# Context attention in pairs of heads, with the attend and output steps one slot later

## The diff under test

- Queries are projected, squared, rotated, turned and split in pairs of heads (512 columns in one instruction where it was 256), in a whole bank each. The squares go to SBUF in one ScalarE instruction, and a VectorE reduction sums them.
- The causal mask is no longer added by a TensorE matmul of 128x128. VectorE adds it while it takes the row maximum, and leaves the masked scores in SBUF; the exponential reads them there.
- Both normalisations of the probabilities are on ScalarE; VectorE had the wider of them.
- Keys are turned into the bank of query pair 0. In a slot, head k-1 is multiplied with the values and head k-2 is projected out; it was k and k-1. Keys and the first query pair are projected up to two groups ahead.
- Of a group's four weight pieces, GpSimd makes the high half of two; ScalarE made all four. Each piece has its own load semaphore.

```diff
-            def score(n, j): ...
-                done(pe, s["exp"], 2 * k)
                 done(pe, s["max"], 2 * k)
-                for t, diagonal, spans in ((0, 0, ((0, 64, 128), (128, 0, 64))), (1, 384, ((192, 0, 320),))):
-                    nc.tensor.matmul(bank(2, diagonal, diagonal + P), m.ident_bf[:], m.causal_bf[:],
-                                     start=True, stop=False, skip_group_check=True)
+                for t, keys in enumerate((((0, 0, 192),), ((192, 128, 192), (384, 0, 128)))):
...
             # TensorE, one slot
+            def slots(n):
+                more, beyond = n + 1 < N, n + 2 < N
                 for j in range(4):
+                    k = 4 * n + j
+                    if more or j < 3:
+                        score((k + 1) // 4, (k + 1) % 4)
                     prob_turn(n, j)
+                    if j == 0 and more:
+                        kv_project(n + 1, 1)
+                        q_project(n + 1, 1, 0)
+                    if j == 1 and more:
+                        q_project(n + 1, 1, 1)
                         k_turn(n + 1)
+                        q_turn(n + 1, 0)
+                    if j == 2 and beyond:
+                        kv_project(n + 2, 0)
+                        q_project(n + 2, 0, 0)
+                    if j == 3 and beyond:
+                        q_project(n + 2, 0, 1)
+                    if j == 3 and more:
+                        q_turn(n + 1, 1)
+                    if k >= 1:
+                        attend((k - 1) // 4, (k - 1) % 4)
+                    if k >= 2:
+                        out_project((k - 2) // 4, (k - 2) % 4)
...
             # ScalarE
-                for t in range(2):
-                    last = nc.scalar.activation(junk[t], q_rows[j % 2][:, P * t:P * t + P], ACT.Square,
-                                                scale=MEAN_SQ, accum_out=rq[:, j, t:t + 1])
+                nc.scalar.activation(squares[jp], q_rows[jp], ACT.Square, scale=MEAN_SQ).then_inc(s["sq"], 1)
...
-                nc.scalar.activation(m.prob[:, j % 2, 0:192], m.prob[:, j % 2, 0:192], ACT.Copy,
-                                     scale=m.inv_sum[:, j % 2, 0:1]).then_inc(s["norm0"], 1)
+                for t, (a0, a1) in enumerate(halves_of_scores):
+                    nc.scalar.activation(m.prob[:, j % 2, a0:a1], m.prob[:, j % 2, a0:a1], ACT.Copy,
+                                         scale=m.inv_sum[:, j % 2, t:t + 1]).then_inc(s["norm"], 1)
...
+            def slots(n):   # ScalarE
+                    if k >= 2:
+                        out_hi((k - 2) // 4, (k - 2) % 4)
+                    if j == 0:
+                        q_hi(n, 1)
+                    if j == 2 and more:
+                        q_hi(n + 1, 0)
+                    if j == 2 and n >= 1:
+                        group_out(n - 1)
+                    if j == 3 and beyond:
+                        k_squares(n + 2)
                     prob_hi(n, j)
+                    if more or j < 3:
+                        exponent((k + 1) // 4, (k + 1) % 4)
+                    if j == 0 and more:
+                        v_hi(n + 1)
+                    if j == 1 and more:
+                        k_hi(n + 1)
+                    if j == 2 and more:
+                        q_squares(n + 1, 1)
+                    if j == 3 and beyond:
+                        q_squares(n + 2, 0)
+                    if more or j < 3:
+                        prob_norm((k + 1) // 4, (k + 1) % 4)
+                    if j % 2:
+                        piece_hi(n, j)
...
             # VectorE
+            def q_sum(n, jp):
+                nc.vector.tensor_reduce(sums, squares[jp].rearrange("p (t h d) -> p t h d", t=2, h=2), AX.X,
+                                        ALU.add).then_inc(s["sqs"], 1)
...
             def row_max(n, j):
-                for t, (a0, a1) in enumerate(((0, 192), (192, 512))):
-                    nc.vector.tensor_reduce(m.neg_max[:, j % 2, t:t + 1], bank(2, a0, a1), AX.X, ALU.max,
-                                            negate=True).then_inc(s["max"], 1)
+                nc.vector.memset(m.max_gate[:], 0.0)
+                for t, (a0, a1) in enumerate(halves_of_scores):
+                    nc.vector.tensor_tensor_reduce(m.prob[:, j % 2, a0:a1], bank(2, a0, a1), m.mask[:, a0:a1], 1.0, -3e38,
+                                                   ALU.add, ALU.max,
+                                                   m.neg_max[:, j % 2, t:t + 1]).then_inc(s["max"], 1)
...
             def row_inv(n, j):
                 nc.vector.reciprocal(m.inv_sum[:, j % 2], m.row_sum[:, j % 2]).then_inc(s["inv"], 1)
-                nc.vector.tensor_scalar(m.prob[:, j % 2, 192:512], m.prob[:, j % 2, 192:512],
-                                        m.inv_sum[:, j % 2, 1:2], None, ALU.mult, ALU.add,
-                                        accum_out=m.norm_sum[:, j % 2, 0:1]).then_inc(s["norm1"], 1)
...
+            def slots(n):   # VectorE
+                    if more or j < 3:
+                        row_max((k + 1) // 4, (k + 1) % 4)
+                    if k >= 2:
+                        out_lo((k - 2) // 4, (k - 2) % 4)
+                    if j == 0:
+                        q_lo(n, 1)
+                    if j == 1 and more:
+                        v_lo(n + 1)
+                    if j == 2 and more:
+                        q_lo(n + 1, 0)
+                    if j == 3 and more:
+                        q_sum(n + 1, 1)
+                    if more or j < 3:
+                        row_inv((k + 1) // 4, (k + 1) % 4)
                     prob_lo(n, j)
+                    if j == 0 and more:
+                        q_rope(n + 1, 0)
+                    if j == 1 and more:
                         k_lo(n + 1)
+                        q_sum(n + 1, 0)
+                    if j == 2 and more:
+                        q_rope(n + 1, 1)
+                    if j == 3 and beyond:
+                        k_rows(n + 2)
...
             # GpSimd, split_piece
                 nc.gpsimd.tensor_tensor(full, w, scale, ALU.mult).then_inc(s["wfull"], 1)
+                if j % 2 == 0:
+                    nc.gpsimd.tensor_tensor(hi, w, scale, ALU.mult).then_inc(s["whi_pool"], 1)
```

More of the change, by code:

```diff
@@ L791, in layer1_ctx_attention @@
     ps_kv = bank(6, 0, 384).rearrange("p (t d) -> p t d", t=3)
-    q_rows = [bank(0, 0, 256), bank(4, 0, 256)]
+    q_rows = [bank(0), bank(4)]
     ps_pT = bank(3)
+    ps_kT = bank(0, 0, 320)
     ps_o = bank(7, 0, 256)
+    s_mask = sem("x1_mask")
+    halves_of_scores = ((0, 192), (192, 512))
     kc = m.rope_a[:].rearrange("p a b c -> p (a b c)")
@@ L830, in load @@
             def load(n):
[L831 to L834, removed]
+                for i, k in enumerate(("wq", "wk", "wv", "wo")):
+                    done(sp, s["wlo"], 4 * n + i - 3)
+                    if i < 3:
+                        sp.dma_start(m.piece[:, i].rearrange("p (c d) -> p c d", c=C),
+                                     wf[k][:, :, bass.ds(n * HD, HD)]).then_inc(s[f"load{i}"], 16)
+                    else:
+                        sp.dma_start(m.piece[:, 3], wf_o[:, n]).then_inc(s[f"load{i}"], 16)
             load(0)
-            sp.wait_ge(s_tab, 7)
+            sp.wait_ge(s_tab, 10)
             at = CONST_AT["cos"][0]
@@ L851, in kv_project @@
                 if part == 0:
[L852 to L853 removed]
+                    done(pe, s["vlo"], 3 * n)
                 else:
@@ L887, in q_turn @@
[L887 to L893, removed]
+                pe.wait_ge(s["ra"], 2 * n + 1)
+                pe.wait_ge(s["rb"], 2 * n + 1)
+                nc.tensor.transpose(ps_kT[:, 0:128], k_a[:, 1], m.ident)
+                nc.tensor.transpose(ps_kT[:, 128:192], k_a[0:64, 0], m.ident[0:64, 0:64])
@@ new lines, in k_turn, with q_project @@
+                last = nc.tensor.transpose(ps_kT[:, 192:320], k_a[:, 2], m.ident)
+                last.then_inc(s["kT"], 1)
+            def q_project(n, jp, t):
+                b, h = n // G, (n % G) * G + 2 * jp
+                kp = 2 * n + jp
+                if t == 0:
+                    done(pe, s["ra"], kp - 1)
+                    done(pe, s["rb"], kp - 1)
+                    if jp == 0:
+                        done(pe, s["khi"], n)
+                        done(pe, s["klo"], n)
+                for c in range(C):
+                    for i, (a, w) in enumerate(PASSES):
+                        last = nc.tensor.matmul(q_rows[jp][:, 256 * t:256 * t + 256],
+                                                hT[:, a, c, bass.ds(b * S + t * P, P)],
+                                                m.w_xq[:, w, c, bass.ds(h * HD, 2 * HD)],
+                                                start=(c == 0 and i == 0), stop=(c == C - 1 and i == 2))
+                if t == 1:
+                    last.then_inc(s["q"], 1)
@@ L894, in q_turn @@
+            def q_turn(n, jp):
+                kp = 2 * n + jp
+                pe.wait_ge(s["rope"], kp + 1)
```

(121 more changed lines are left out.)

197 lines of the change are left out of this document (63 added, 134 removed).

## What the kernel has to compute

```python
q = rms_norm((x @ wq).reshape(B, L, 16, 128), q_norm_w)
k = rms_norm((x @ wk).reshape(B, L, 4, 128), k_norm_w)
v = (x @ wv).reshape(B, L, 4, 128)
k_ctx = rms_norm((h_ctx_kv @ wk_ctx).reshape(B, T, 4, 128), k_norm_w)
v_ctx = (h_ctx_kv @ wv_ctx).reshape(B, T, 4, 128)
q = q * cos + rotate_half(q) * sin
k = k * cos + rotate_half(k) * sin
k_full, v_full = concatenate of context and own, each repeated for 4 query heads
scores = einsum('blhd,bmhd->bhlm', q, k_full) / sqrt(128) + causal mask over the own keys
out = einsum('bhlm,bmhd->blhd', softmax(scores), v_full) @ wo
```

## The kernel as it stood

| what | before |
|---|---|
| median time of three runs | 792.66 us |
| the profiled execution's own time, and its span | 791.24 us, 789.5 us |
| the scores' matmuls of the context loop (L912), first and last start | 85.7 and 404.2 us |
| busy in the span: PE, DVE, ACT, POOL | 84%, 85%, 72%, 66% |
| mean granted TensorE clock | 0.941 |

### Its profile

The page is one execution under the profiler, slowest core; times in us unless marked ns, Lnnn a source line. Parts: engine busy times, 40 slices in busy tenths (PEclk is TensorE's granted clock), DMA queues, the critical chain, the costliest instruction groups (busy, mean ns, idle before and its releaser), DMA issues. The chain is left out here.

```text
span 789.5 us, 20418 instructions
## 1 busy us (share of the span) xinstructions
PE 660.8 (84%) x6581; PEld 548.0 (69%) x6581; DVE 669.5 (85%) x1984; ACT 569.2 (72%) x1719; POOL 519.1 (66%) x672
## 2 busy tenths in 40 slices
PE   3535799998999999999865699999999999983697
PEld 1424677777777777777744588888888888872365
DVE  5988688888888888888857899999999999976687
ACT  6942588888788888888853487888888888873632
POOL 2671467777677777777754778778778778784323
PEclk9755899999999999999998899999999999997889
DMA  8401011000000001101002000000000000000000
GB/s 310 133 0 46 3 29 29 29 29 27 16 25 25 23 29 29 29 29 29 28 28 15 1 15 9 8 8 9 8 15 8 9 8 8 9 8 27 1 27 28
DMA packets 36487, 22.64 MB, mean 29 GB/s; under 512 B 10912, under 2 KB 34592, under 8 KB 36128
## 3 DMA queue, kind: packets, MB, share of 16 engines
q1 hardware_dynamic: 36384, 21.35, 9.4%
HBM read 20.29 MB, written 1.05 MB: 27 GB/s over the span
## 5 line engine op out<-in xcount | busy, mean ns | idle before, releaser
L1626 DVE SCALAR_TENSOR_TENSOR rope_b<-ps,w_xkv,const 64x256 f32<-64x256 f32 x256 | 123.8, 483 | 8.2
L1724 POOL TENSOR_TENSOR qkT<-rope_a,qkT 128x512 f16<-128x512 f32 x64 | 74.2, 1159 | 54.8 <-ACT qkT L1544 54.8
L1435 PE MATMUL ps<-hT,w_fqkv 128*128 128x256 f16 x768 | 94.9, 274 | 4.2 <-DVE rope_b L1626 2.7
L1717 POOL TENSOR_TENSOR rope_a<-rope_a,rope_b 128x512 f32<-128x512 f32 x64 | 81.8, 1278 | 13.0 <-DVE rope_b L1626 13.0
L1435 PEld LDWEIGHTS ps<-hT,w_fqkv 128*128 128x128 f16 x768 | 75.4, 98 | 13.4 <-issue 3.2
L1048 ACT ACTIVATE prob<-ps,exp_bias,small 128x192 f32<-128x192 f32 (+1 forms) x128 | 71.2, 561 | 15.4 <-DVE exp_bias L1189 13.4
L1298 POOL TENSOR_TENSOR rope_b<-rope_b 128x256 f32<-128x256 f32 x64 | 46.7, 729 | 46.9 <-DVE rope_b L1173 46.8
L939 PE MATMUL ps<-probT,vpair 128*128 128x128 f16 (+1 forms) x768 | 63.9, 233 | 16.0 <-DVE probT L1206 15.9
L939 PEld LDWEIGHTS ps<-probT,vpair 128*128 128x128 f16 x768 | 52.2, 98 | 25.0 <-DVE probT L1206 22.8
L1551 ACT ACTIVATE prob<-prob,neg_max 128x128 f32<-128x128 f32 (+1 forms) x128 | 56.7, 443 | 9.1 <-DVE neg_max L1637 9.1
L1622 DVE SCALAR_TENSOR_TENSOR rope_a<-ps,w_xkv,const 128x256 f32<-128x256 f32 x128 | 61.2, 478 | 0.6 <-PE ps L1435 0.5
(11 more groups left out here) (227 smaller groups left out, 2000.6 us busy)
## 6 DMA issues: line engine op xcount, KB each, us to landing
w_fo<-in_L_xattn_wq SPq DMA_DIRECT2D x2, 1024.0 KB, 10.0
w_fo<-in_L_xattn_wo SPq DMA_DIRECT2D x2, 1024.0 KB, 5.7
piece<-in_L_ffn_wq SPq DMA_DIRECT2D x16, 128.0 KB, 2.2
piece<-in_L_ffn_wk SPq DMA_DIRECT2D x16, 128.0 KB, 2.3
piece<-in_L_ffn_wv SPq DMA_DIRECT2D x16, 128.0 KB, 2.4
piece<-in_L_ffn_wo SPq DMA_DIRECT2D x16, 128.0 KB, 2.4
piece<-in_L_ffn_we SPq DMA_DIRECT2D x32, 64.0 KB, 1.9
x<-in_x SPq DMA_DIRECT2D x2, 512.0 KB, 6.5
```

The lines of the kernel that those rows point to most:

```text
L1435: last = nc.tensor.matmul(bank(j % 2, 256 * i, 256 * i + 256), m.w_fqkv[:, w, c, i, bass.ds(h * HD, HD)], hT[:, a, c, bass.ds(b * S, S)], ...
L1626: nc.vector.scalar_tensor_tensor(out=rope_b[to, j % 2, cols], in0=bank(j % 2)[of, cols], scalar=bias[of, i, h:h + 1], in1=sinT[of], op0=AL ...
L1717: nc.gpsimd.tensor_tensor(rope_a[:, j % 2], rope_a[:, j % 2], rope_b[:, j % 2], ALU.add).then_inc(s["rope"], 1)
L1724: nc.gpsimd.tensor_tensor(m.qkT[:, j % 2, 1], rope_a[:, j % 2], m.qkT[:, j % 2, 0], ALU.subtract).then_inc(s["qlo"], 1)
```

## Measured

Change in run time: -2.8%.

The changed kernel takes 769.70 us, the median of four runs (768.60 to 771.23), against 791.56 us for the kernel before (789.67 to 794.32): 21.9 us less, a ratio of 0.9719 with a 95% interval of 0.9695 to 0.9742. The profiled execution took 768.89 us, its span is 767.1 us, at a mean granted clock of 0.933.

A forecast was written before the change was run, and what follows sets the result against it. VectorE's list with its waits was taken to bound the loop: 4.3 + 0.35 = 4.65 us a slot, 0.33 us less, 21 us over 64 slots; fill and drain give back 2 to 3 us: 774 us, range 759 to 789.

The forecast's parts named there:

- VectorE's list with its waits bounds the loop: Context loop: VectorE's 4.38 us of work plus waits for ScalarE's high halves set the 4.98 us slot; TensorE follows closely.
- VectorE's work hardly shrinks, by 0.1 us a slot: VectorE in the loop: losing the 0.55 us wide normalisation is nearly offset by masked maximum and sum of squares; net -0.1 us.
- The waits for the high halves go, and 0.2 to 0.3 us of waiting stays: VectorE's 0.51 us waits for ScalarE's high halves go; the maximum, exponential, reciprocal round keeps 0.2 to 0.3 of 0.6 us.
- ScalarE gets lighter too: ScalarE in the context loop: claimed to have less work after the change; no size given.
- TensorE saves about 0.3 us a slot by the mask and by half the instructions of the query projection: TensorE in the loop: two mask matmuls and half the query projection's instructions go, about 0.3 us a slot.
- Filling and draining the longer chain gives back 2 to 3 us: At the ends of the context loop: longer fill and drain cost 2 to 3 us of the gain.
- The way to the other side: Rival in the loop: exponential round, longer maximum and GpSimd delaying turned queries take 5.2 us a slot, 806 us; slower 0.10.

## Looking back

### Why the prediction was right in its time, and which of its steps missed

**The outcome and its main cause.** The forecast was 774 us with a range of 759 to 789; 769.7 us was measured, and "faster" held. The gain is that of the context loop, 25.0 us in 63 slots. Its main cause, as far as the runs separate the parts of the change, is two moves that pay only together: the wide normalisation went from VectorE to ScalarE, and half of the weight pieces' high halves went from ScalarE to GpSimd. VectorE's busy time fell from 4.42 to 4.19 us a slot, and ScalarE's did not grow (4.13 to 4.08 us). With only the normalisation put back on VectorE the kernel took 790.49 us, 16 to 21 us more. With only the high halves put back on ScalarE it took 790.83 us, 20.7 us more, by the trace not for ScalarE's load (0.14 us a slot more, with 0.75 us idle) but because GpSimd stood waiting for the copies (68.3 us between 180 and 380 us, where it was 42.6) and its sum of the rotation came 1.42 us late once in each group. Each of the two returns nearly the whole gain, so their shares cannot be added up. The other parts of the change were not taken out one by one, but for one that brought nothing. Moving the normalisation alone in the kernel before made it 0.85% slower (803.83 against 797.21 us), though VectorE's busy share fell to 0.70.

**"VectorE's list with its waits bounds the loop."** Half right. With the normalisation alone moved, VectorE's busy time fell from 4.42 to 3.67 us a slot, and the slot grew from 5.06 to 5.24 us. VectorE then waited 1.32 us a slot for the high half of the output, which stood behind both normalisations in ScalarE's list. So what bounds the kernel before is a round through several engines: a wait on one is the other's list.

**"VectorE's work hardly shrinks, by 0.1 us a slot."** The forecast's own terms add up to 0.07 us. This is the term that was mis-sized: it shrank by 0.23 us (4.42 to 4.19). The masked maximum was to cost 0.35 us more, from 0.42 and 0.55 us for its two parts; it took 352 and 485 ns, against 346 and 480 ns for the plain one. Its two read-outs of 83 ns and a memset of 59 ns overlap the rest: from the start of the maximum to the start of the product behind it, it was 0.78 us and is 0.81 us. The normalisation took a read-out of 83 ns with it, which the forecast left out. The split of a pair of heads (676 ns for what was twice 413) and the sum of squares (672 ns for a pair) came out as estimated. In the other direction the busy time hides a growth: the product ahead of the exponential went from 0.45 to 0.56 us, since what holds it lasts longer. Before, all 30 held products (of 39) waited for a GpSimd instruction of 0.73 us that scales a weight piece; now 20 of 32 wait for GpSimd's sum of the rotation, 1.27 us for a pair of heads, and last 0.70 or 1.07 us.

**"The waits for the high halves go, and 0.2 to 0.3 us of waiting stays."** The direction was right: those two waits, 0.51 us a slot, are gone. But 0.47 us a slot stayed idle, now mostly the wait for the exponential (0.34 us). The sum of the forecast kept 0.35 us, more than the 0.2 to 0.3 us of its own sentence, and so put the saving at 0.25 us of 0.6; it was 0.17 us of 0.64. The two misses, 0.13 us more from work and 0.08 us less from waits, partly cancelled. The slot came out at 4.66 us where 4.65 was forecast, and that this is so close is luck: the slot before had been taken as 4.98 us (its stretch divided by 64 where it holds 63 slots) and was 5.06. The loop gave 0.40 us a slot where 0.33 was forecast, 25.0 us in place of 21, and this is the 4 us by which the forecast was too high.

**"ScalarE gets lighter too."** Hardly: 4.13 to 4.08 us a slot. What the squares and the copies took off, the wide normalisation put back.

**"TensorE saves about 0.3 us a slot by the mask and by half the instructions of the query projection."** The busy time did fall, by (72.35 + 72.41) / 160 of 5.06 less (72.60 + 73.23) / 160 of 4.66 = 4.58 - 4.25 = 0.33 us. The reason given was wrong for its larger part: six matmuls of 256 columns took 0.82 us, where twelve of 128 took 0.83 us. From the first mask matmul to the end of the scores it was 0.94 us, and it is 0.83 us without the mask. The other 0.2 us are not traced to a cause.

**"Filling and draining the longer chain gives back 2 to 3 us."** It was 2.3 us at the end, the loop started 0.8 us earlier, and the rest of the program added 1.1 us: 2.6 us in all.

**The way to the other side, a slot of 5.2 us through the exponential and GpSimd's third operation.** It did not come about; but its two parts are real. The wait for the exponential is the largest of VectorE now, and GpSimd's longer instructions do reach the round, through the held product: with two instructions of one SBUF tensor each in place of the product of the row maximum and the inverse norm the kernel took 763.03 us, 7 us less (4 to 6 us by the ratios).

**What stays open.** What the later attend and output steps (each head multiplied with the values, and projected out, one slot later) are worth by themselves. With them alone in the kernel before, the time was 916.27 us with the split of the output late in VectorE's slot, and 821.58 us with the split early, in which TensorE waited 36.9 us for a copy of the group sum that stood late in ScalarE's list. Neither is a fair trial. Queries in pairs and the mask on VectorE were not tried alone. The early release of the scores' bank was: with the scores waiting for the exponential again the kernel took 769.54 us, and the changed kernel 769.70 and 770.11. Copies of the weight pieces at the front of ScalarE's slot, which would tell its load from GpSimd's waits, were not tried either.

### What to carry to other kernels

In a loop that passes from engine to engine and keeps three of them busy for 87 to 91% of it, no busy share names the bound: a copy of 0.4 us in every second slot cost 0.31 us a slot, on an engine with 0.75 us idle, by the trace because a fourth engine waited for it. Look for who waits for a piece of work before you move it. Try every hand-over (the split that frees a bank, the copy that empties one) at the front of the slot of the engine that makes it; the same step with the split at the end of the slot took over 90 us more. Look at the smallest instructions of the round for a mean well above their minimum: one was held by GpSimd, and splitting it in two took 4 to 7 us off the kernel.

### What the runs showed of the hardware that was not expected

- A VectorE product of 128x2 numbers with both inputs in SBUF lasted 0.160 us alone and up to 1.22 us beside a GpSimd instruction; the hold counts as busy time. Beside GpSimd's power instruction it was not held, in ten of ten cases (0.16 us). All 128 instructions with one SBUF tensor and a scalar per partition that took its place lasted 202 to 216 ns.
- The exponential took longer with its input in SBUF, written over in place, than from PSUM: 544 and 639 ns for 192 and 320 columns, against 512 and 609 ns before.
- The maximum that also adds a mask and writes the sum out takes 352 and 485 ns, against 346 and 480 ns for the maximum alone.
- The query projection's matmuls, which follow each other closely, cost here by columns and not by number: 0.82 us for six of 256 columns, 0.83 us for twelve of 128.
